# Graph attention on eight cores: the last group's masks, copies, sums and normalising rearranged between VectorE, ScalarE and TensorE

## The chip, the cores and the metric

One Trainium2 chip, eight cores. The batch has 16 graphs; every core takes two of them, and no core waits for another. The metric is the device time of the slowest core in microseconds.

## The reference

Two graph layers with a residual and a layer norm each. What the change touches is the second, multi-head attention over the nodes of a graph with an adjacency mask, then a gate:

```python
    q = (x @ Wq.T).reshape(b, n, NH, DK)      # n = 512 nodes, 256 features, 8 heads of 32
    k = (x @ Wk.T).reshape(b, n, NH, DK)
    v = (x @ Wv.T).reshape(b, n, NH, DK)
    scores = jnp.einsum('bqhd,bkhd->bhqk', q, k) / jnp.sqrt(jnp.float32(DK))
    scores = jnp.where((adj != 0)[:, None, :, :], scores, -jnp.inf)
    attn = jax.nn.softmax(scores, axis=-1)
    c = jnp.einsum('bhqk,bkhd->bqhd', attn, v).reshape(b, n, h)
    gate = jax.nn.sigmoid(jnp.concatenate([c, x], axis=2) @ Wg.T + bg)
    y = gate * x + (1.0 - gate) * c
    x = layernorm(x + y)
```

A row of the adjacency without any edge gives no number in the reference; the kernel carries a flag for each row (`row_flag`, 1 or not a number) into the result.

## The kernel before

All engines run lists of instructions written out by hand, with semaphores between them; the order of each list is what sets the order of the work. A core has B = 2 graphs (n = 0, 1), and each graph's eight heads are two groups (g = 0, 1) of four, so there are four groups of heads in a row: (0,0), (0,1), (1,0), (1,1). Each has 16 score tiles of 128 keys by 512 queries; over all groups the tiles are numbered 0 to 63. The last group (1,1) has tiles 48 to 63, and the group in front of it, (1,0), is called the third.

For a score tile TensorE multiplies K by Q into a PSUM bank (`st_scores`, L524), and the bank must hold the mask first. The mask comes in one of three ways (`st_mask`): by a product of the identity and the bf16 mask on TensorE (L515), by a copy of ScalarE (tiles in `PLACED`, L861), or by a copy of VectorE (tiles in `PLACED_BY_DVE`, L1067). In the last group the tiles take turns on two banks, so the mask of a tile can be placed once the exponential of the tile two before it is done. ScalarE takes the exponential out of PSUM into `probs` (L875). The order of the tiles in a group is such that key blocks 0 and 1 are complete after 6 and 8 tiles, block 2 after 12 and block 3 after 16. `attend_values` (L543) multiplies a complete key block with the values into `av_ps`, four times for a group; for the first block of a group `av_ps` must have been copied away.

The denominators: GpSimd adds the key blocks of `probs` together (L1327, `add_to_first`), in the last group GpSimd adds the second block and VectorE the third (L1112, `add_third_to_first`). Then `row_sums` on TensorE (L552) sums over the keys into `misc_ps`. VectorE finishes a group (`finish_group`): transpose of the sums (L1088), reciprocal (L1094), transpose back (L1099), and two products with the copied values, one for each half of the nodes (L1105). ScalarE's `copy_group` (L883) has copied `av_ps` into `cT` before.

The gate: `gate_c` (L586) and `gate_x` (L579) on TensorE add the gate's two inputs into PSUM, ScalarE takes the tanh (L889), VectorE mixes (L1128, L1133, `mix`), TensorE transposes the result (L601, L608), VectorE takes mean and variance (L1139, L1143), GpSimd takes the inverse root of the variance, and ScalarE and VectorE write the normalised result (L895, L1161), which SyncE stores in four transfers of 256 KB. Mixing and normalising of graph 0 lie inside the last group; those of graph 1 are the end of the kernel.

On TensorE the last group reads, in order: tiles 48 and 49, the last value product of the third group, four gate products of graph 0, tiles 50 to 53 with a gate product behind each, tiles 54 and 55 with a part of graph 1's `gate_x` behind each, the first value product of the last group, tiles 56 and 57 likewise, the third group's `row_sums`, tiles 58 and 59, a value product, tiles 60 to 63 with graph 0's transposes and a value product among them, the last `row_sums`, the last value product, and the gate of graph 1 (group by group, both halves of each).

On VectorE it reads: `flag_rows` of both graphs, the halved bias, `mix` of graph 0 (both halves), `finish_group(1, 0)`, `add_third_to_first(1, 1)`, statistics of graph 0, `finish_group(1, 1)`, `mix` of graph 1, its statistics and normalising.

## Time and profile before

| | before |
|---|---|
| median of three runs | 153.6 us (153.60 to 153.61) |
| profiled execution, device time | 153.72 us |
| its span on core 3, the slowest | 151.9 us |
| spans of the other cores | 148.2 to 150.7 us |
| busy: TensorE, VectorE, ScalarE, GpSimd | 93%, 75%, 53%, 58% of the span |
| granted TensorE clock, core 3 | 0.995 |
| DMA over the span | 15.49 MB, mean 102 GB/s |

The span runs from the first to the last instruction of the core; the device time has 1.8 us more around it. Times in the views are microseconds from the start of the span. A busy share says how long an engine had an instruction in work, and pipelined matmuls count as busy to their modelled ends, so which engine sets the time is read from the chain of waits. In a timeline row, the text in brackets at the end is the idle time before the instruction and what ended it.

### The profile page before, as it was taken

How to read it: one execution, taken by the hardware profiler on the slowest of the kernel's cores; microseconds unless marked ns; L12 is line 12 of the kernel's file. 1: busy time of each engine (PE TensorE's matmuls, PEld its weight loads, DVE VectorE, ACT ScalarE, POOL GpSimd, SP SyncE). 2: the span in 40 equal slices, each digit the busy share in tenths (PEclk: the TensorE clock that was granted, in tenths of full speed). 3: DMA queues.
4: the chain of work that ended last, by engine and by line, in shares of the span. 5: the costliest groups of instructions: out<-in, count | busy, mean ns of one | idle time of the engine just before them, and what ended most of it. 6: DMA issues, size and time to landing. Idle time of an engine off the chain costs nothing.

```text
span 151.9 us, 2382 instructions; the slowest of 8 cores (148.2 to 151.9 us)
## 1 busy us (share of the span) xinstructions
PE 141.9 (93%) x769; PEld 95.1 (63%) x769; DVE 114.2 (75%) x302; ACT 81.3 (53%) x159; POOL 87.5 (58%) x98
## 2 busy tenths in 40 slices
PE   7999999999999999998999999989999999999840
PEld 7798998988768778673423543344465666354730
DVE  0185868778988999989626999599859709598591
ACT  3123779430635326556666973975736397554811
POOL 3301478014145950000799999999999943987430
PEclk9999999999999999999999999999999999999997
DMA  3799999600047996049405860000000000000404
GB/s 77 165 334 309 323 310 282 223 5 0 0 106 163 209 209 150 1 101 209 113 1 145 201 144 6 2 0 0 1 1 6 0 0 0 0 6 0 138 0 138
DMA packets 10050, 15.49 MB, mean 102 GB/s; under 512 B 1333, under 2 KB 3637, under 8 KB 10038
## 3 DMA queue, kind: packets, MB, share of 16 engines
q1 hardware_dynamic: 10038, 15.34, 38.0%
q8 instruction: 6, 0.10, 0.3%
q14 instruction: 6, 0.05, 0.1%
HBM read 7.87 MB, written 1.05 MB: 59 GB/s over the span
## 4 chain that ended last, share of the span: by engine, by line
PE 77%; DVE 9%; ACT 6%; SPq 3%; DMA 2%; issue 1%; POOLq 0%; POOL 0%; DVEq 0%; ACTq 0%
PE s_ps L487 10%; PE av_ps L543 9%; PE st_ps L524 6%; PE st_ps L626 6%; PE st_ps L515 4%; PE s_ps L439 4%; DVE s_ps L1061 4%; PE misc_ps L552 3%; PE work_ps L449 3%; SPq L318 3%; PE s_ps L586 2%; PE misc_ps L439 2%; PE s_ps L419 2%; PE work_ps L396 2%; PE st_ps L396 2%; PE work_ps L467 2%
## 5 line engine op out<-in xcount | busy, mean ns | idle before, releaser
L1327 POOL TENSOR_TENSOR probs<-probs 128x512 f32<-128x512 f32 x40 | 50.3, 1288 | 23.2 <-PE av_ps L543 22.3
L1061 DVE CUSTOM_DVE_ANT_0 s_ps<-s_ps,mask_q 128x512 f32<-128x512 f32 x64 | 44.1, 702 | 6.6 <-PE s_ps L487 6.3
L875 ACT ACTIVATE probs<-st_ps 128x512 f32<-128x512 f32 x50 | 28.7, 600 | 21.8 <-PE st_ps L524 14.7
L487 PE MATMUL s_ps<-k_stack,q_stack 96*128 96x512 f32 x64 | 27.2, 430 | 1.6 <-DVE row_max L1061 1.1
L524 PE MATMUL st_ps<-q_stack,k_stack 98*128 98x512 f32 x50 | 26.0, 534 | 0.1
L487 PEld LDWEIGHTS s_ps<-k_stack,q_stack 96*128 96x128 f32 x64 | 11.9, 188 | 15.5 <-DVE row_max L1061 10.3
L543 PE MATMUL av_ps<-probs,v 128*32 128x512 f32 x128 | 17.1, 604 | 0.0
L515 PE MATMUL st_ps<-mask_k,ident_bf 128*128 128x512 bf16 x33 | 12.8, 388 | 0.5 <-ACT xs L841 0.3
L524 PEld LDWEIGHTS st_ps<-q_stack,k_stack 98*128 98x128 f32 x50 | 9.7, 195 | 4.1 <-ACT st_ps L861 1.7
L626 PE MATMUL st_ps<-ones_row 128*128 128x128 f32 x38 | 8.8, 429 | 1.1 <-DVE minus_half L1165 1.1
L515 PEld LDWEIGHTS st_ps<-mask_k,ident_bf 128*128 128x128 bf16 x33 | 3.2, 97 | 10.5 <-ACT probs L875 6.5
L875 ACT ACTIVATE probs<-work_ps 128x512 f32<-128x512 f32 x14 | 8.3, 592 | 2.7 <-PE work_ps L524 2.7
L1313 POOL TENSOR_SCALAR var<-mv 128x2 f32<-128x2 f32 x4 | 1.5, 381 | 13.7 <-DVE mv L1032 13.7
L626 PEld LDWEIGHTS st_ps<-ones_row 128*128 128x128 f32 x38 | 8.3, 331 | 1.7 <-DVE minus_half L1165 1.1
L1061 DVE DVE_READ_ACCUMULATOR2_ANT row_max<- 128x1 f32 x64 | 9.0, 141 | 0.0
L861 ACT CAST st_ps<-mask_k 128x512 f32<-128x512 bf16 x15 | 8.9, 592 | 0.2
L439 PE MATMUL s_ps<-wh,att 128*128 128x256 f32 x32 | 8.2, 379 | 0.0
L1345 POOL TENSOR_TENSOR mixing<-wh,y 128x256 f32<-128x256 f32 x8 | 7.8, 990 | 0.4 <-DVE y L1105 0.4
L1128 DVE SCALAR_TENSOR_TENSOR mixing<-mixing 128x256 f32<-128x256 f32 x8 | 3.3, 420 | 5.9 <-ACT mixing L889 5.9
L524 PE MATMUL work_ps<-q_stack,k_stack 98*128 98x512 f32 x14 | 7.3, 536 | 0.0
L1307 POOL TENSOR_TENSOR xs<-att,xs 128x512 fp32r<-128x512 f32 x2 | 2.5, 1282 | 8.3 <-ACT xs L806 8.3
L439 PEld LDWEIGHTS s_ps<-wh,att 128*128 128x128 f32 x32 | 6.1, 190 | 0.8
(217 smaller groups left out, 309.6 us busy)
## 6 DMA issues: line engine op xcount, KB each, us to landing
q_stack<-q_parts SPq DMA_DIRECT2D x24, 128.0 KB, 2.4
k_stack<-xs SPq DMA_DIRECT2D x24, 128.0 KB, 2.5
probs<-in_adjT SPq DMA_DIRECT2D x2, 1024.0 KB, 12.3
adj_in<-in_adj SPq DMA_DIRECT2D x2, 1024.0 KB, 14.4
att<-in_xT SPq DMA_DIRECT2D x2, 512.0 KB, 8.7
y<-in_x SPq DMA_DIRECT2D x2, 512.0 KB, 14.6
out_x<-out_sb SPq DMA_DIRECT2D x4, 256.0 KB, 2.2
w_in<-in_w SPq DMA_DIRECT2D x1, 256.0 KB, 3.4
```

Source lines behind the costliest of these rows:

```text
L396: last = pe.matmul(ps, w(ct), xx(ct), start=(ct == 0 and i == 0), stop=(ct == CT - 1 and i == 2))
L439: last = pe.matmul(h_ps[n][it // 2][:, (it % 2) * H:(it % 2) * H + H], att[:, n, jt, it * P:it * P + P], wh[:, n, jt, :], start=(jt == 0 a ...
L487: pe.matmul(s_ps[:, tile % 2, :], q_stack[0:96, n, s, qt * P:(qt + 1) * P], k_stack[0:96, n, s, :], start=True, stop=True).then_inc(s_read ...
L515: pe.matmul(st_ps_of(tile), ident_bf[:], mask_k[:, n, kt, :], start=True, stop=False, skip_group_check=True)
L524: pe.matmul(st_ps_of(tile), k_stack[0:98, n, s, kt * P:(kt + 1) * P], q_stack[0:98, n, s, :], start=False, stop=True, skip_group_check=Tru ...
L543: last = pe.matmul(av_ps[DK * h4:DK * h4 + DK, :], v[:, n, kt, DK * s:DK * s + DK], probs[:, buffer_of(n, g, kt), h4, :], start=(kt == 0), ...
L626: pe.matmul(st_ps[:, 1, 0:P], ones_row[:], ones_row[:], start=True, stop=True)
L861: act.copy(st_ps_of(tile), mask_k[:, tile // SCORES, ORDER[tile % S_TILES][0], :]).then_inc(mask_placed, 1)
L875: act.activation(probs[:, buffer_of(n, g, kt), h4, :], st_ps_of(tile), ACT.Exp, scale=SCALE).then_inc(probs_ready, 1)
L1061: dve.tensor_tensor_reduce(s_ps[:, tile % 2, :], s_ps[:, tile % 2, :], mask_q[:, n, i % NT, :], 1.0, 2 * MASKED, ALU.add, ALU.max, row_max ...
L1327: last = pool.tensor_tensor(probs[:, first, h4], probs[:, first, h4], probs[:, other, h4], ALU.add)
L1345: pool.tensor_tensor(diff[n][:, g, cols], x1T[n][:, g, cols], cT[n][:, g, cols], ALU.subtract).then_inc(diff_ready, 1)
```

## The change

It does the following, all in or behind the last group:

- VectorE places the masks of tiles 50, 51, 52, 54 and 56; TensorE's mask products for them go.
- VectorE, and no longer ScalarE, copies the third group's values out of `av_ps` (`copy_third_group`), between masks 51 and 52, and signals `av_copied_dve`.
- TensorE does `row_sums(1, 0)` behind tile 53 and its gate product, ahead of tile 54; before, behind tile 57.
- On VectorE `finish_group(1, 0)` stands between masks 52 and 54, ahead of `mix(0, 0)`; mask 56 stands between the two halves of `mix`.
- `finish_last_group` takes the place of `finish_group(1, 1)`: no copy of the last values by ScalarE; the transpose back and the product are done by halves, and the product reads `av_ps` directly.
- The gate products of graph 1 go by halves: both groups of the first half, then both of the second.
- For graph 0 VectorE multiplies mean and flag (`flag_mean(0, half)`); on GpSimd three of five small steps for a half remain, and ScalarE scales with `rstd1`.

```diff
--- before.py
+++ after.py
-PLACED_BY_DVE = (20, 26, 30, 31, 36, 42)
+PLACED_BY_DVE = (20, 26, 30, 31, 36, 42, 50, 51, 52, 54, 56)
+LAST = GROUPS * B - 1
...
-                if kt == 0 and u:
+                if kt == 0 and GROUPS * n + g == LAST:
+                    pe.wait_ge(av_copied_dve, 1)
+                elif kt == 0 and u:
                     pe.wait_ge(av_copied, GROUPS * n + g)
...
             for i in range(4):
                 st_tile(1, 1, i + 2)
                 gate_c(0, 1, i // CT, i % CT)
+            row_sums(1, 0)
             for i in range(6, 8):
                 st_tile(1, 1, i)
                 gate_x(1, 0, i % CT)
...
                 gate_x(1, 1, i % CT)
-            row_sums(1, 0)
             for i in range(10, 12):
...
-            for g in range(GROUPS):
-                for half in range(2):
+            for half in range(2):
+                for g in range(GROUPS):
                     for ft in range(CT):
                         gate_c(1, g, half, ft)
...
-            exp_tiles(1, 1, 0)
-            copy_group(1, 0)
-            exp_tiles(1, 1, 4, 2)
+            exp_tiles(1, 1, 0, 6)
             act.wait_ge(bg_halved, 1)
             tanh_gate(0, 0)
             tanh_gate(0, 1)
             exp_tiles(1, 1, 6, 10)
-            copy_group(1, 1)
...
+            def copy_third_group():
+                dve.wait_ge(av_done, NT * LAST)
+                dve.tensor_copy(cT[1][:, 0, :], av_ps[:]).then_inc(av_copied_dve, 1)
+
+            def finish_last_group():
+                turn_sums(1, 1)
+                dve.wait_ge(sums_turned, LAST + 1)
+                dve.reciprocal(rec_by_node[:], sums_by_node[:].rearrange("p (b c) -> p b c", c=DK)[:, :, 0]
+                               ).then_inc(sums_inverted, 1)
+                dve.wait_ge(sums_inverted, LAST + 1)
+                blocks = N // DK // 2
+                for half in range(2):
+                    cols, here = slice(half * HN, half * HN + HN), slice(half * blocks, half * blocks + blocks)
+                    dve.transpose(rec[:, cols], rec_by_node[:, here, None].broadcast_to([P, blocks, DK])
+                                  ).then_inc(rec_ready, 1)
+                    dve.wait_ge(rec_ready, LAST + half + 1)
+                    dve.wait_ge(av_done, NT * (LAST + 1))
+                    dve.tensor_tensor(cT[1][:, 1, cols], av_ps[:, cols], rec[:, cols], ALU.mult).then_inc(c_ready, 1)
...
+            place_mask(50)
+            place_mask(51)
+            copy_third_group()
+            place_mask(52)
+            finish_group(1, 0)
+            place_mask(54)
             mix(0, 0)
+            place_mask(56)
             mix(0, 1)
-            finish_group(1, 0)
             add_third_to_first(1, 1)
-            mean_var1(0, 0)
-            mean_var1(0, 1)
-            finish_group(1, 1)
+            for half in range(2):
+                mean_var1(0, half)
+                flag_mean(0, half)
+            finish_last_group()
...
                 pool.wait_ge(rstd1_ready, done)
-                pool.wait_ge(row_flag_ready, n + 1)
-                pool.tensor_tensor(rstd1f[:, n, tiles], rstd1[:, n, tiles], row_flag[:, n, tiles], ALU.mult
-                                   ).then_inc(rstd1f_ready, 1)
-                pool.tensor_scalar(minus_mean[:, n, tiles], mv1[:, n, tiles, 0], -1.0, 1.0, ALU.mult, ALU.mult
-                                   ).then_inc(minus_mean_ready, 1)
                 pool.wait_ge(minus_mean_ready, done)
-                pool.wait_ge(rstd1f_ready, done)
-                pool.tensor_tensor(shift1[:, n, tiles], minus_mean[:, n, tiles], rstd1f[:, n, tiles], ALU.mult
-                                   ).then_inc(shift1_ready, 1)
+                pool.tensor_tensor(shift1[:, n, tiles], minus_mean[:, n, tiles], rstd1[:, n, tiles], ALU.mult
+                                   ).then_inc(shift1_ready_0, 1)
```

How this moves the instructions is seen on two engines. TensorE in the last group, from tile 52 to the first part of graph 1's gate, before:

```order
L515 MATMUL st_ps<-mask_k,ident_bf 128x512 [waits mask_k_made,probs_ready]
L524 MATMUL st_ps<-q_stack,k_stack 128x512 [waits max_rows_placed_7]
L586 MATMUL work_ps<-y,wgc 128x256 [waits c_ready]
L524 MATMUL st_ps<-q_stack,k_stack 128x512 [waits mask_placed]
L586 MATMUL work_ps<-y,wgc 128x256 [waits c_ready]
L515 MATMUL st_ps<-mask_k,ident_bf 128x512 [waits mask_k_made,probs_ready]
L524 MATMUL st_ps<-q_stack,k_stack 128x512
L579 MATMUL s_ps<-x_hi,wgx_hi 128x256 [waits max_lo_made]
```

and in the change:

```order
L526 MATMUL st_ps<-q_stack,k_stack 128x512 [waits max_rows_placed_7,mask_placed_dve]
L590 MATMUL work_ps<-y,wgc 128x256 [waits c_ready]
L526 MATMUL st_ps<-q_stack,k_stack 128x512 [waits mask_placed]
L590 MATMUL work_ps<-y,wgc 128x256 [waits c_ready]
L556 MATMUL misc_ps<-probs,ones_row 32x512 [waits probs_added,probs_ready,max_lo_made,sums_turned]
L556 MATMUL misc_ps<-probs,ones_row 32x512 x3
L526 MATMUL st_ps<-q_stack,k_stack 128x512 [waits mask_placed_dve]
L583 MATMUL s_ps<-x_hi,wgx_hi 128x256 [waits max_lo_made]
```

The mask products (L515, now L517) of tiles 52 and 54 are gone, the scores wait for `mask_placed_dve` instead, and the sums (`misc_ps`, L556) stand ahead of tile 54. VectorE from the halved bias to the addition of the third buffer, before:

```order
L1263 TENSOR_SCALAR half_bg<-half_bg 128x2 [waits bg_loaded]
L1128 SCALAR_TENSOR_TENSOR mixing<-mixing 128x256 [waits tanh_ready,diff_ready]
L1133 SCALAR_TENSOR_TENSOR mixing<-mixing,wh 128x256 [waits gated]
...
L1088 STREAM_TRANSPOSE sums_by_node<-misc_ps 128x512 [waits sums_ready]
L1094 RECIPROCAL rec_by_node<-sums_by_node 128x16 [waits sums_turned]
L1099 STREAM_TRANSPOSE rec<-rec_by_node 128x512 [waits sums_inverted]
L1105 TENSOR_TENSOR y<-y,rec 128x256 [waits av_copied,rec_ready] x2
L1112 TENSOR_TENSOR probs<-probs 128x2048 [waits probs_added,probs_ready]
```

and in the change:

```order
L1290 TENSOR_SCALAR half_bg<-half_bg 128x2 [waits bg_loaded]
L1067 CAST st_ps<-mask_k 128x512 [waits probs_ready] x2
L1103 COPY y<-av_ps 128x512 [waits av_done]
L1067 CAST st_ps<-mask_k 128x512 [waits probs_ready]
L1088 STREAM_TRANSPOSE sums_by_node<-misc_ps 128x512 [waits sums_ready]
L1094 RECIPROCAL rec_by_node<-sums_by_node 128x16 [waits sums_turned]
L1099 STREAM_TRANSPOSE rec<-rec_by_node 128x512 [waits sums_inverted]
L1127 TENSOR_TENSOR y<-y,rec 128x256 [waits av_copied_dve,rec_ready] x2
L1067 CAST st_ps<-mask_k 128x512 [waits probs_ready]
L1150 SCALAR_TENSOR_TENSOR mixing<-mixing 128x256 [waits tanh_ready,diff_ready]
...
L1067 CAST st_ps<-mask_k 128x512 [waits probs_ready]
```

In the first piece six rows that repeat the mixing (L1128, L1133) are left out behind the first two, in the second three behind the first (L1150, L1155). The finishing of the third group (L1088 to L1105, now to L1127) stood behind all mixing of graph 0 and stands ahead of it, and ahead of the mask copies of tiles 54 and 56.

## Rows read from the trace of the kernel before

All are of core 3, the slowest, but for groups 1 and 8. In group 8 a row has the slice in us, its length, then for TensorE, its weight loads, VectorE, ScalarE and GpSimd the busy us with the number of instructions, the granted TensorE clock as a share of 2.4 GHz, the DMA share and GB/s.

**Rows 1.** View of the cores: span and mean granted TensorE clock.

```profile
core 3: 151.9 us, clock 0.995
...
core 5: 150.7 us, clock 0.982
```

**Rows 2.** The page: the chain that ended last, by engine.

```profile
PE 77%; DVE 9%; ACT 6%; SPq 3%; DMA 2%; issue 1%; POOLq 0%; POOL 0%; DVEq 0%; ACTq 0%
```

**Rows 3.** Chain in order of time, last group: start us, length us, what.

```profile
120.48 0.21 PE st_ps L515
120.69 0.24 PE st_ps L524
...
121.86 0.61 ACT probs L875
...
124.14 0.39 PE st_ps L515
...
127.66 0.32 PE st_ps L515
...
129.89 1.00 PE misc_ps L552 x8
130.89 0.32 PE st_ps L515
...
136.58 1.92 PE misc_ps L552 x16
...
139.36 3.67 PE s_ps L586 x16
```

**Rows 4.** Timeline of VectorE: start us, us, engine, line, operation, out<-in, count.

```profile
120.66 0.16 DVE L1263 TENSOR_SCALAR half_bg<-half_bg 128x2 f32<-128x2 f32 x1
...
130.96 0.72 DVE L1088 STREAM_TRANSPOSE sums_by_node<-misc_ps 128x512 f32<-128x512 f32 x1 [1.61 <-PE misc_ps L552]
...
133.50 2.82 DVE L1112 TENSOR_TENSOR probs<-probs 128x2048 f32<-128x2048 f32 x1
...
138.56 0.72 DVE L1088 STREAM_TRANSPOSE sums_by_node<-misc_ps 128x512 f32<-128x512 f32 x1 [0.35 <-PE misc_ps L552]
...
145.19 0.43 DVE L1139 BATCH_NORM_STATS2 stats<-work_ps 128x6 f32<-128x256 f32 x1
...
146.27 0.16 DVE L1151 TENSOR_TENSOR mean_flagged<-mv,row_flag 128x2 f32<-128x2 f32 x1
```

**Rows 5.** Line 1067, VectorE's mask copies: ns min/median/max, first and last start.

```profile
L1067 DVE CAST st_ps<-mask_k x2: 732/732/732, 82.0 to 98.7; 128x512 f32<-128x512 bf16 x2
```

**Rows 6.** Timeline of TensorE: tile 53, its gate product, graph 1's transposes.

```profile
123.13 0.50 PE L524 MATMUL st_ps<-q_stack,k_stack 98*128 98x512 f32 x1
123.47 0.60 PE L586 MATMUL work_ps<-y,wgc 128*128 128x256 f32 x2
...
144.50 0.33 PE L601 MATMUL work_ps<-ident,mixing 128*128 128x128 f32 x1 [0.59 <-DVE mixing L1133]
```

**Rows 7.** Timeline of GpSimd: subtractions, the last group's addition, subtractions.

```profile
121.91 1.40 POOL L1345 TENSOR_TENSOR mixing<-wh,y 128x256 f32<-128x256 f32 x2
127.77 5.19 POOL L1327 TENSOR_TENSOR probs<-probs 128x512 f32<-128x512 f32 x4 [4.46 <-PE av_ps L543]
133.39 3.52 POOL L1345 TENSOR_TENSOR mixing<-wh,y 128x256 f32<-128x256 f32 x2 [0.43 <-DVE y L1105]
```

**Rows 8.** Slices of 1 us: core 0 (two rows), core 1 (one), core 3 (two).

```profile
142.00:143.00 1.00, 0.63 (x6) 0.44 (x4) 0.93 (x6) 0.00 (x0) 0.09 (x1) 1.00 0.00 0
...
145.00:146.00 1.00, 0.00 (x0) 0.00 (x0) 0.61 (x2) 0.56 (x1) 0.03 (x1) 0.57 0.21 73
...
14.00:15.00 1.00, 1.00 (x6) 1.00 (x6) 1.00 (x4) 0.29 (x1) 1.00 (x2) 0.50 1.01 240
...
146.00:147.00 1.00, 0.05 (x1) 0.00 (x0) 0.97 (x5) 0.00 (x0) 0.59 (x2) 1.00 0.00 0
...
150.00:151.00 1.00, 0.00 (x0) 0.00 (x0) 0.00 (x0) 0.00 (x0) 0.00 (x0) 0.62 0.76 259
```

More of the change, by code:

```diff
@@ L180, in gnn_kernel @@
         sum0, rsum0, var0, rstd0 = (per_node(name) for name in ("sum0", "rsum0", "var0", "rstd0"))
-        var1, rstd1, rstd1f = (per_node(name) for name in ("var1", "rstd1", "rstd1f"))
+        var1, rstd1 = (per_node(name) for name in ("var1", "rstd1"))
         minus_mean, shift1, mean_flagged = (per_node(name) for name in ("minus_mean", "shift1", "mean_flagged"))
@@ L267, in gnn_kernel @@
         av_copied = sem("av_copied")
+        av_copied_dve = sem("av_copied_dve")
         sums_ready = sem("sums_ready")
@@ L283, in gnn_kernel @@
         rstd1_ready = sem("rstd1_ready")
-        rstd1f_ready = sem("rstd1f_ready")
         minus_mean_ready = sem("minus_mean_ready")
@@ L287, in gnn_kernel @@
         shift1_ready = sem("shift1_ready")
+        shift1_ready_0 = sem("shift1_ready_0")
         out_ready = [[sem(f"out_ready_{n}_{j}") for j in range(2)] for n in range(B)]
@@ L892, in normalise_tiles @@
             def normalise_tiles(n, half, tiles):
-                act.wait_ge(shift1_ready, 2 * n + half + 1)
+                act.wait_ge(shift1_ready if n else shift1_ready_0, half + 1)
                 for tt in tiles:
                     last = act.activation(out_sb[:, n, tt, :], result_ps(n, tt), ACT.Identity,
-                                          bias=shift1[:, n, tt:tt + 1],
-                                          scale=(rstd1 if n else rstd1f)[:, n, tt:tt + 1])
+                                          bias=shift1[:, n, tt:tt + 1], scale=rstd1[:, n, tt:tt + 1])
                 last.then_inc(out_ready[n][half], 1)
@@ L1103, in normalise_group @@
                 dve.wait_ge(rec_ready, GROUPS * n + g + 1)
-                dve.wait_ge(av_copied, GROUPS * n + g + 1)
+                if n:
+                    dve.wait_ge(av_copied_dve, 1)
+                else:
+                    dve.wait_ge(av_copied, g + 1)
                 dve.tensor_tensor(cT[n][:, g, cols], cT[n][:, g, cols], rec[:, cols], ALU.mult).then_inc(c_ready, 1)
@@ L1144, in mean_var1, with flag_mean @@
                 last.then_inc(mv1_ready, 1)
-            def flag_mean(half):
+            def flag_mean(n, half):
                 tiles = slice(2 * half, 2 * half + 2)
-                dve.wait_ge(mv1_ready, 2 + half + 1)
+                dve.wait_ge(mv1_ready, 2 * n + half + 1)
                 dve.wait_ge(row_flag_ready, 2)
-                dve.tensor_tensor(mean_flagged[:, 1, tiles], mv1[:, 1, tiles, 0], row_flag[:, 1, tiles], ALU.mult
-                                  ).then_inc(mean_flagged_ready, 1)
+                if n:
+                    dve.tensor_tensor(mean_flagged[:, 1, tiles], mv1[:, 1, tiles, 0], row_flag[:, 1, tiles], ALU.mult
+                                      ).then_inc(mean_flagged_ready, 1)
+                else:
+                    dve.scalar_tensor_tensor(out=minus_mean[:, 0, tiles], in0=mv1[:, 0, tiles, 0], scalar=-1.0,
+                                             in1=row_flag[:, 0, tiles], op0=ALU.mult, op1=ALU.mult
+                                             ).then_inc(minus_mean_ready, 1)
             def normalise_half(half):
@@ L1274, in _ @@
                 mean_var1(1, half)
-                flag_mean(half)
+                flag_mean(1, half)
             for half in range(2):
```

## The prediction

> **What bounds the kernel now.** I read the view of the cores first, then the page's chain of waits, then the same chain in order of time for the last group, and last the timelines of the engines that meet there. Core 3 is the slowest, 151.9 us, and the next is 1.2 us behind it [rows 1]; the time is core 3's. Its chain is TensorE for 77%, VectorE for 9% [rows 2]. In the last group the chain runs on TensorE almost without a break: from 120.48 to 143.03 there is one stretch on ScalarE, from 121.86 to 124.14 [rows 3]. So two things follow. A mask product taken from TensorE gives its time back; a microsecond in which TensorE waits is a microsecond of the kernel. The profiled execution took 153.72 us (span 151.9 and 1.8 around it), the median of the runs is 153.60, so 0.12 below; I sum on the profiled one and take 0.12 off at the end.
>
> I name the score tiles of the last group by number, 48 to 63. In the chain the mask product of tile 50 is the row at 120.48, that of tile 54 the row at 124.14, that of tile 56 the row at 127.66; the sums of the third group are the row at 129.89, those of the last group the row at 136.58 [rows 3].
>
> **What the masks give.** Five mask products go: tiles 50, 51, 52, 54 and 56. On the chain one costs 0.21 at tile 50 [rows 3], and two more alike; tile 54's costs 0.39 because it begins after a wait. Tile 56's costs 0.32 but stands behind the value products, and with the scores' 0.24 makes 0.56; the scores alone would meet the break behind the value products themselves, so between 0.24 and 0.56, and I take 0.40: 0.16 saved. Together 1.18 us at most (3 x 0.21 + 0.39 + 0.16), if every mask is in place when TensorE comes.
>
> **Tiles 50 to 53: the masks come late.** VectorE ends its row flags and the halved bias at 120.82 [rows 4]. The first mask copy can start no sooner, at about 120.75 with the overlap of neighbours. A mask copy takes 0.73 [rows 5], so tile 50's is there at 121.5; TensorE wanted it at 120.48. After a mask that comes late the scores start 0.06 after it and last 0.50 (mask of tile 53: the product starts at 123.13 and takes 0.50) [rows 6]. So tile 50 ends at 122.05, where it now ends at 120.93: 1.1 later. Then: the exponential of 50 (0.61 each, [rows 3]) ends at 122.7; VectorE has by then placed 51 (122.15) and copied the third group's values (a copy of this size out of PSUM I take at 0.7, the mask copy's 0.73 being the nearest row; bounds 0.5 and 1.0, and it costs nothing while it stays under the exponential). Mask 52 starts at 122.75, is there at 123.5, its scores end at 124.05, the gate product behind it at 124.5 (two instructions, 0.43 of progress). Tile 53, whose mask ScalarE places, and its gate product end at 125.15. The gate product behind tile 53 now ends at 123.47 + 0.60 = 124.07 [rows 6]. **Term 1: +1.1 us**, with the three mask products already off. Bounds: 0.3 (if only tile 50 is late and the rest catches up) and 1.6.
>
> **The sums of the third group, moved forward.** This is the part that decides. TensorE now does these sums behind tile 57 and goes on at once with tile 58, which needs nothing from VectorE. In the change they stand ahead of tile 54. VectorE's order is: masks 50 and 51, the copy, mask 52, then the whole finishing of group three, and only then mask 54. The finishing waits for the sums, and TensorE's next instruction behind the sums is the score product of tile 54, which waits for that mask. So TensorE stands still for the whole finishing and one mask copy. From the rows: the sums end at 125.15 + 1.00 = 126.15; VectorE starts 0.07 later (130.96 after sums that ended at 130.89) and is through with the finishing 2.54 later, at 133.50 now [rows 3, 4], so at 128.76; the mask is there at 129.49; the scores end at 130.05. Idle on TensorE: 126.15 to 129.55, **3.4 us**. Tile 54 now ends at 124.77 (its mask at 124.14, 0.39, and scores of 0.24) [rows 3], so it comes 5.28 later. Queued behind this wait on TensorE are all later tiles, both gate products of the second graph's x and the value products; waiting for it beside them are ScalarE's exponentials and, through the first value product, GpSimd's addition.
>
> The cover that this turn-around has now is lost: at present TensorE works on tiles 58 to 61 while VectorE inverts the sums, and nobody waits.
>
> What comes off again further on: the 1.00 of the sums and the slower start behind them (mask of 58 costs 0.32 after them, 0.23 otherwise), 1.09; and tile 56's 0.16. TensorE alone would thus reach the last sums 5.28 - 1.25 = 4.03 later, at 140.61.
>
> **The other path to the last sums.** GpSimd's addition for the last group starts 0.11 after the first value product of that group (127.66 to 127.77) and lasts 5.19; VectorE's addition of the third buffer takes 2.82 [rows 3, 4, 7]. The value product ends 5.28 later, at 132.94. GpSimd is then through at 138.24 and VectorE at 141.1. Here 2.82 needs a word. It began 0.11 behind a pair of GpSimd subtractions that took 3.52, where such a pair takes 1.40 [rows 4, 7]: the pair stood still for 2.1, which is about VectorE's own work, and VectorE for the other 0.7, the first subtraction. In the change the subtractions are ready when the addition ends, so they start first again and I keep 2.82. The Trainium skill (SBUF — State Buffer, section on the two separate sides) says that two such operations take a shared pair of ports exclusively and that whoever starts first holds it for its whole instruction. The trace agrees, by the 2.1 and the 0.7; by that rule the path would be 0.7 shorter only if VectorE came first, and TensorE's 140.61 would then bind. VectorE must also be through with eight mixing steps and mask 56 by 138.24; from 129.49 it has 8.7 us for these nine instructions, and would need nearly 1 us for each to be late. So the last sums start at 141.15 instead of 136.58. **Term 2: with term 1 in it, +4.57** at the start of the last sums; 4.03 is the lower bound.
>
> **The end.** I count from the end E of the third-buffer addition (now 136.32). Now the statistics of the last graph start at E + 8.87 [rows 4]. In the change VectorE has the statistics of both halves first (1.9 us, through at 138.21 now, that is 138.56 less the idle 0.35) and two flag steps, 0.2 each by the row at 146.27 [rows 4]: free at E + 2.3, when the sums are done too (E + 1.98). Transpose and reciprocal take 1.04 of the finishing's 2.54 (0.72 is the transpose), half of the second transpose 0.4 and one of the two products 0.4: the first half of the values is there at E + 4.2. TensorE needs it at E + 3.8 (value product 0.86, four gate instructions at 3.67/16 each [rows 3]), so waits 0.4, and its twelve remaining gate instructions end at E + 7.1 (2.75, and 0.1 for the restart). From gates to statistics are 2.16 now, of them 0.59 in a wait on the mixing [rows 6], which by then is over: E + 8.67. **Term 3: -0.2** (bounds -0.8, if the halves really overlap, and +0.3, if the wait on the mixing stays). What ScalarE loses (two copies) and GpSimd loses (three small steps a half) lies beside this and I give it nothing: its cover is the gate products, and if that went, the normalising of graph one would show in front of ScalarE's last tanh.
>
> Sum: 153.72 + 4.57 - 0.2 = 158.1, less 0.12: **158.0 us**.
>
> **The rivals.** *A, the clock falls in the new gap.* TensorE's granted clock has two levels, 2.4 and 1.2 GHz. On core 0 the last matmul ended at 142.63 and the clock was at the lower level for most of 145 to 146 (mean 0.57), so it fell some 2.5 us later; a gap of 3.4 us can be enough. On core 1 it stood at 1.2 GHz for about 3.4 us while TensorE worked: 13 to 16 at 0.50, one of those three rows is shown, with 0.95 in the slice before and 0.84 in the one after [rows 8]. Half of that is lost work, 1.7 at most; part of a low stretch would lie in the gap, so 1.6. On core 3 this gives 159.6; on another core it first eats that core's distance of 1.2 or more, and adds 0.4 at most. Against it: core 3 itself held the full clock until past 150 (mean 0.62 in that slice), some 4 us behind its last matmul at 146.05 [rows 8], and the gap is only a little longer than the shortest case. The Trainium skill (TensorE: Matmul & The Clock Gate, in the table on why this matters) likewise warns of idle gaps between bursts of matmuls; by it this rival is live, and core 0's row bears it out.
>
> *B, a smaller loss.* The early masks catch up, or the additions do not bind: 0.5 to 1.1 less, 156.9 to 157.5. For it: lower bounds above.
>
> *C, faster.* The masks' 1.18 us come through and no wait replaces them: 153.60 - 1.18 - 0.2 = 152.2. This takes that tile 54's mask is in place when the sums of group three are finished; it decides at that point alone, and break-even is a turn-around of sums to mask of under about 0.3 us where the rows give 3.3. Against it is the order of VectorE's instructions.
>
> *D, it does nothing measurable*, because gain and loss cancel or another core's path hides it. Every core has the same order, so I see no way.
>
> **The numbers.** Forecast (157.6 to 158.6) 0.57, A 0.24, B 0.12, C 0.05, D 0.02. The range 156.7 to 159.8 holds the forecast, A and most of B. Against 0.2%, about what a measurement of this kernel can tell from no change: faster 0.05 (C), same 0.02 (D), slower 0.93.
>
> **What would show it.** Right: TensorE's first score product behind the third group's sums has some 3.4 us of idle before it, released by VectorE's mask copy; VectorE's mask copy for tile 50 starts near 120.8; the last sums start near 141 and are released by VectorE's addition. A granted clock below 1 behind the gap shows A. The prediction is wrong if TensorE has no idle stretch over 2 us ahead of tile 54, or if the statistics of the last graph start less than 8.2 or over 9.3 behind E.

## The result, and the profile after

The changed kernel takes **159.02 us** in the median of its three runs (158.96 to 159.11), beside 153.61 for the kernel before on the same chip (153.60 to 154.11). The ratio, estimated over all of these runs, is 1.0346, 95% interval 1.0305 to 1.0386. It is 5.4 us slower. The forecast was 158.0, the range 156.7 to 159.8. (Left out of every median, range and ratio are executions in which two or more cores of a die had about 0.82 of the full clock throughout, and those over 1.5% above the fastest of the same kernel, where single cores stood at a lower mean clock: 157.05 and 157.44 us of the sums forward with the mixing first, 163.15 of the gap put into the kernel before, 161.15 of tile 54's mask back on TensorE, and 154.26 of the last experiment.)

In the view of the cores (span, mean granted TensorE clock) the slowest core is now core 2, where it was core 3 [rows 1]:

```profile
core 2: 157.2 us, clock 0.987
...
core 6: 152.1 us, clock 0.998
core 7: 156.8 us, clock 0.969
```

Seven of eight cores lie between 153.7 and 157.2, and their clock is 0.968 to 0.987. Core 6 alone has 0.998, and it is also the fastest, by 1.6. In the kernel before the means were 0.982 to 0.998. That is a first hint that the clock takes part; the mean alone does not say where. The page's chain of waits by engine, to be laid beside [rows 2]:

```profile
PE 63%; DVE 20%; ACT 5%; issue 4%; POOL 3%; DMA 2%; POOLq 0%; DVEq 0%; ACTq 0%
```

TensorE had 77% of the chain and VectorE 9%. The end is now set by VectorE for long stretches, and the timeline of TensorE on core 2 tells where (in brackets the idle before a row, and what ended it):

```profile
118.32 1.99 PE L590 MATMUL work_ps<-y,wgc 128*128 128x256 f32 x8
121.32 0.50 PE L526 MATMUL st_ps<-q_stack,k_stack 98*128 98x512 f32 x1 [1.00 <-DVE st_ps L1067]
...
123.32 0.50 PE L526 MATMUL st_ps<-q_stack,k_stack 98*128 98x512 f32 x1 [0.40 <-DVE st_ps L1067]
...
124.85 1.06 PE L556 MATMUL misc_ps<-probs,ones_row 128*32 128x512 f32 x8
129.19 0.67 PE L526 MATMUL st_ps<-q_stack,k_stack 98*128 98x512 f32 x1 [3.27 <-DVE st_ps L1067]
...
142.32 1.92 PE L556 MATMUL misc_ps<-probs,ones_row 128*32 128x512 f32 x16 [0.52 <-DVE probs L1134]
...
145.04 4.12 PE L590 MATMUL s_ps<-y,wgc 128*128 128x256 f32 x16
```

Tile 50 waits 1.00 for its mask and tile 52 waits 0.40. Then, behind the sums of the third group (124.85), tile 54 waits 3.27. All three are released by VectorE's mask copy, L1067. VectorE's timeline over the same stretch shows what it does meanwhile:

```profile
120.58 1.27 DVE L1067 CAST st_ps<-mask_k 128x512 f32<-128x512 bf16 x2
121.77 0.68 DVE L1103 COPY y<-av_ps 128x512 f32<-128x512 f32 x1
122.57 0.69 DVE L1067 CAST st_ps<-mask_k 128x512 f32<-128x512 bf16 x1
125.98 0.72 DVE L1088 STREAM_TRANSPOSE sums_by_node<-misc_ps 128x512 f32<-128x512 f32 x1 [2.72 <-PE misc_ps L556]
...
127.77 0.76 DVE L1127 TENSOR_TENSOR y<-y,rec 128x256 f32<-128x256 f32 x2
128.45 0.69 DVE L1067 CAST st_ps<-mask_k 128x512 f32<-128x512 bf16 x1
129.04 0.42 DVE L1150 SCALAR_TENSOR_TENSOR mixing<-mixing 128x256 f32<-128x256 f32 x1
...
132.47 0.42 DVE L1155 SCALAR_TENSOR_TENSOR mixing<-mixing,wh 128x256 f32<-128x256 f32 x1
...
139.34 2.73 DVE L1134 TENSOR_TENSOR probs<-probs 128x2048 f32<-128x2048 f32 x1 [6.44 <-POOL probs L1361]
...
150.53 0.43 DVE L1161 BATCH_NORM_STATS2 stats<-work_ps 128x6 f32<-128x256 f32 x1
```

VectorE is idle for 2.72 us until the sums end, finishes group three from 125.98 to 128.5, and only then places tile 54's mask. TensorE, which could have used the mask at 125.9, waits for all of it. The same three idles stand on every core within 0.1.

The clock is in the slices of 1 us of core 2 (columns as in [rows 8]):

```profile
128.00:129.00 1.00, 0.00 (x0) 0.00 (x0) 1.00 (x3) 0.00 (x0) 0.00 (x0) 1.00 0.00 0
129.00:130.00 1.00, 0.81 (x3) 0.72 (x4) 0.97 (x4) 0.11 (x1) 0.00 (x0) 0.68 0.00 0
...
131.00:132.00 1.00, 1.00 (x4) 0.81 (x4) 0.97 (x3) 0.00 (x0) 0.00 (x0) 0.50 0.00 0
...
133.00:134.00 1.00, 1.00 (x10) 0.16 (x8) 0.00 (x0) 0.27 (x1) 0.00 (x0) 1.00 0.00 0
```

The clock falls just as TensorE comes back to work and stays at 1.2 GHz (0.50) until 132.8. TensorE is busy all that time and gets about half as far. On core 6 it does not fall, though the idle is the same:

```profile
114.66 1.99 PE L590 MATMUL work_ps<-y,wgc 128*128 128x256 f32 x8
...
125.53 0.50 PE L526 MATMUL st_ps<-q_stack,k_stack 98*128 98x512 f32 x1 [3.27 <-DVE st_ps L1067]
...
137.19 1.07 PE L556 MATMUL misc_ps<-probs,ones_row 128*32 128x512 f32 x8 [0.59 <-DVE probs L1134]
```

Cores start the last group at different times, so I compare by two distances from a common point, the start of the first gate product of the last group (the x8 row at 118.32 above): to the start of the last sums, and to the end of the span. In the kernel before, on core 3, that first product is this row, and the last sums start at 136.58 [rows 3]:

```profile
118.49 1.99 PE L586 MATMUL work_ps<-y,wgc 128*128 128x256 f32 x8
```

| | TensorE's clock behind the gap | to the last sums | to the end | last sums to end |
|---|---|---|---|---|
| before, all cores | no gap | 18.1 | 33.4 to 34.1 | 15.3 on core 3 |
| after, core 6 | holds | 22.53 | 37.44 | 14.91 |
| after, seven cores | falls | 23.8 to 25.0 | 38.7 to 39.8 | 14.9 on core 2 |

So waits alone cost 4.43 up to the last sums, the end gives back 0.4, and the clock adds 1.3 to 2.5 on a core where it falls.

### The profile page after: what moved, and what is told of

It reads as the page before. It is cut to its first block, busy times and chain, and to the rows that moved or that the text cites. A ratio compares the mean times of both kernels' runs of the same rounds, so it can differ in the third digit from the quotient of the medians.

```text
span 157.2 us, 2371 instructions; the slowest of 8 cores (152.1 to 157.2 us)
## 1 busy us (share of the span) xinstructions
PE 142.4 (91%) x764; PEld 95.7 (61%) x764; DVE 117.0 (74%) x311; ACT 80.7 (51%) x157; POOL 86.5 (55%) x94
## 4 chain that ended last, share of the span: by engine, by line
PE 63%; DVE 20%; ACT 5%; issue 4%; POOL 3%; DMA 2%; POOLq 0%; DVEq 0%; ACTq 0%
PE s_ps L489 10%; PE st_ps L630 6%; PE st_ps L526 5%; PE av_ps L547 5%; PE work_ps L451 5%; PE s_ps L441 4%; DVE s_ps L1061 4%; PE st_ps L517 3%; POOL probs L1361 2%; PE misc_ps L441 2%; PE s_ps L421 2%; PE misc_ps L556 2%; PE work_ps L398 2%; PE st_ps L398 2%; ACT probs L879 2%
## 5 line engine op out<-in xcount | busy, mean ns | idle before, releaser
L517 PE MATMUL st_ps<-mask_k,ident_bf 128*128 128x512 bf16 x28 | 11.2, 399 | 0.5 <-ACT xs L845 0.3
L517 PEld LDWEIGHTS st_ps<-mask_k,ident_bf 128*128 128x128 bf16 x28 | 2.8, 98 | 8.3 <-ACT probs L879 5.3
L1134 DVE TENSOR_TENSOR probs<-probs 128x2048 f32<-128x2048 f32 x1 | 2.7, 2728 | 6.4 <-POOL probs L1361 6.4
```

The costliest lines, as they stand in the source:

```text
L517: pe.matmul(st_ps_of(tile), ident_bf[:], mask_k[:, n, kt, :], start=True, stop=False, skip_group_check=True)
```

## The experiments

Two questions had to be told apart: do the waits alone make the time forecast, 158.0, with the clock on top; and does it come from the order of sums, finishing and mask, or from moving five masks at all. A diff is against the changed kernel where nothing else is said. "To the last sums" and "to the end" are the two distances of the table above.

**The gap filled.** Twelve products whose result nobody reads stand between the third group's sums and tile 54. They keep TensorE busy; the waits for VectorE stay.

```diff
             row_sums(1, 0)
+            for _ in range(12):
+                pe.matmul(s_ps[:, 1, :], minus_ident[:], x1_hi[:, 1, 0, :], start=True, stop=True)
             for i in range(6, 8):
```

> The changed kernel with 12 matmuls of 128x512 on TensorE between the third group's sums and tile 54, into a bank that nothing reads before it is started afresh (about 2.8 us of work in the gap of 3.3). Their results are not used. Theory (the part of the loss beyond the waits is a granted clock that falls because of the gap): the mask of tile 54 comes at the same time, the clock stays at 2.4 GHz on all cores behind it, from the first gate product to the end 37.4 us on every core, 157.7 us. Rival (the clock falls for another reason, or the rest is not the clock): some cores still show 0.5 behind the gap and the time stays at 159.0. Second rival (the filling itself delays tile 54): over 159.

Measured: 157.74 and 158.36 us, ratio 1.0281 (1.0231 to 1.0331). The timeline of TensorE on core 2:

```profile
125.93 3.03 PE L778 MATMUL s_ps<-x_hi,minus_ident 128*128 128x512 f32 x12
129.27 0.50 PE L526 MATMUL st_ps<-q_stack,k_stack 98*128 98x512 f32 x1 [0.31 <-DVE st_ps L1069]
...
140.94 1.92 PE L556 MATMUL misc_ps<-probs,ones_row 128*32 128x512 f32 x16 [0.58 <-DVE probs L1136]
```

Tile 54 comes as late as in the changed kernel, but no core has a slice at the lower clock behind it as long as TensorE works, and on all eight the last sums come at 22.5 to 22.6. To the end it is 37.4 to 38.1, where 37.4 was expected on every core. The mean of the two runs is 158.05: what the forecast gave for the waits alone. The missing 1.0 up to 159.02 is what the clock costs the whole chip. Two runs are few for that difference, but the distances on the cores, 22.5 to 22.6 against 23.8 to 25.0, do not overlap.

**The gap put into the kernel before.** If the waits make the loss, then the order alone must make it there, without the other four masks, the copy and the new end. The edit is against the kernel before.

```diff
-PLACED_BY_DVE = (20, 26, 30, 31, 36, 42)
+PLACED_BY_DVE = (20, 26, 30, 31, 36, 42, 54)
...
+            row_sums(1, 0)
             for i in range(6, 8):
...
-            row_sums(1, 0)
...
+            finish_group(1, 0)
+            place_mask(54)
             mix(0, 0)
             mix(0, 1)
-            finish_group(1, 0)
```

> The reverse test, on the kernel before: only the third group's sums moved ahead of tile 54, its finishing ahead of the mixing, and tile 54's mask placed by VectorE behind that finishing. Nothing else of the change is in it. Theory: these three together are enough for the loss: TensorE idle 3.2 us ahead of tile 54, last sums 21.4 us after the first gate product of the group (18.1 before), 157.0 where the clock holds, and up to 158.5 where it falls on the slowest core. Rival (the loss needs the late masks of tiles 50 to 52 or the new end as well): under 155.

Measured: 158.22 and 158.60 us beside 153.68 to 154.74 for the kernel before; with two runs there is no interval. On core 2:

```profile
116.59 1.99 PE L586 MATMUL work_ps<-y,wgc 128*128 128x256 f32 x8
...
126.44 0.50 PE L524 MATMUL st_ps<-q_stack,k_stack 98*128 98x512 f32 x1 [3.27 <-DVE st_ps L1067]
...
138.04 1.92 PE L552 MATMUL misc_ps<-probs,ones_row 128*32 128x512 f32 x16 [0.41 <-DVE probs L1112]
```

The idle of 3.27 is there on every core. Core 2 kept its clock: last sums at 138.04 - 116.59 = 21.45. On the seven others the clock fell, 22.8 to 24.2. So this order is enough for most of the loss, 3.3 of the 4.4 us on a core that keeps its clock; the other 1.1 goes with the late masks of tiles 50 and 52, whose idles are absent here.

**Only tile 54's mask back to TensorE.** `place_mask(54)` and 54 in `PLACED_BY_DVE` go; sums and finishing stay where the change has them.

> The changed kernel with tile 54's mask given back to TensorE, one line of VectorE's list gone. The smallest undoing of the gap. Theory: no idle ahead of tile 54, but then GpSimd's addition starts while VectorE mixes graph 0; the mixing steps last up to 1.5 us under it, mask 56 is queued behind the first four, so TensorE waits 2 to 3 us at tile 56 and perhaps again at graph 0's transposes, and the time is 157 to 160. Rival (the mask of 54 was all): 154.

Measured: 157.50 to 157.68, ratio 1.0233 (1.0189 to 1.0276). The wait ahead of tile 54 is gone and another takes its place at tile 56. TensorE and then VectorE, on core 2:

```profile
130.35 0.80 PE L526 MATMUL st_ps<-q_stack,k_stack 98*128 98x512 f32 x1 [2.34 <-DVE st_ps L1067]
```

```profile
127.88 0.42 DVE L1150 SCALAR_TENSOR_TENSOR mixing<-mixing 128x256 f32<-128x256 f32 x1
128.33 1.37 DVE L1155 SCALAR_TENSOR_TENSOR mixing<-mixing,wh 128x256 f32<-128x256 f32 x1
129.62 0.68 DVE L1067 CAST st_ps<-mask_k 128x512 f32<-128x512 bf16 x1
```

Mask 56 is placed behind the finishing and half the mixing, and a mixing step takes 1.37 instead of 0.42 once GpSimd's addition has begun (128.12 on this core). On the five cores that kept their clock the last sums come at 21.1, where the changed kernel has 22.53: some 3.0 of the 4.4 us remain. The clock fell on three cores, among them the two slowest.

**Masks ahead of the finishing.** If only mask 54 stood wrong, this order should give the time back.

```diff
             place_mask(52)
-            finish_group(1, 0)
             place_mask(54)
-            mix(0, 0)
+            finish_group(1, 0)
             place_mask(56)
+            mix(0, 0)
             mix(0, 1)
```

> The changed kernel with one thing moved on VectorE: the mask copy of tile 54 stands ahead of the third group's finishing and the one of tile 56 right behind it, ahead of the mixing of graph 0. Theory (TensorE stands still because mask 54 is queued behind a finishing that waits for sums which TensorE has just done): the idle of 3.3 us ahead of tile 54 goes to under 0.2, no core's clock falls there, the last sums start about 0.9 later than before after the first gate product of the group (19.0 against 18.1 us), 154.1 us. Rival 1 (the loss is in VectorE's added work as a whole, or in the order of sums and finishing, whatever stands before the mask): stays at 157 or more. Rival 2 (a new wait at tile 56 takes the place): idle of 1 to 2 us there, 155.5.

**A miss.** Measured: 159.73 (159.39 to 160.07), ratio 1.0387 (1.0347 to 1.0427), no better than the changed kernel. The wait at tile 54 is gone. TensorE's next long idle stands at graph 0's transposes, 2.71 on every core; here on core 0:

```profile
137.38 1.12 PE L605 MATMUL work_ps<-ident,mixing 128*128 128x128 f32 x4 [2.71 <-DVE mixing L1155]
```

It waits for the mixing. The clock fell there on seven cores. On core 5, which kept it, the last sums come at 137.98 - 116.32 = 21.66, 0.9 sooner than in the changed kernel; the clock takes that back elsewhere. VectorE on core 0, and GpSimd behind it:

```profile
129.01 0.42 DVE L1150 SCALAR_TENSOR_TENSOR mixing<-mixing 128x256 f32<-128x256 f32 x1
129.46 1.42 DVE L1155 SCALAR_TENSOR_TENSOR mixing<-mixing,wh 128x256 f32<-128x256 f32 x1
130.80 1.50 DVE L1150 SCALAR_TENSOR_TENSOR mixing<-mixing 128x256 f32<-128x256 f32 x1
```

```profile
129.31 5.54 POOL L1361 TENSOR_TENSOR probs<-probs 128x512 f32<-128x512 f32 x4 [6.19 <-PE av_ps L547]
```

The step that starts before GpSimd's addition takes 0.42; the next four take 1.39 to 1.50, about one of its four additions (5.54/4 = 1.39) each, and the two after them 0.83 and 0.94. Without the gap the addition starts sooner after the value product and the mixing comes under it. In the changed kernel all eight mixing steps start ahead of the addition, on every core, and cost 0.42 each. So the gap had hidden a second conflict. The Trainium skill (SBUF — State Buffer, section "SBUF: two separate sides") says that of a VectorE instruction with two SBUF inputs and a GpSimd instruction that reads SBUF the one that starts first holds the shared pair of ports for its whole length, and the other is blocked. The trace agrees: 0.42 before, 1.39 to 1.50 behind the addition's start, while in the experiment before this one the mask copy at 129.62, with one input, still takes 0.68. My expectation had left this out, though I had used the same conflict for the 2.82 of the addition.

**Sums forward, but the mixing first.** This tells whether the sums' place itself costs. VectorE's order is masks 50 and 51, the copy, masks 52 and 54, half the mixing, mask 56, the other half, and the finishing last.

```diff
             place_mask(52)
-            finish_group(1, 0)
             place_mask(54)
             mix(0, 0)
             place_mask(56)
             mix(0, 1)
+            finish_group(1, 0)
```

> The changed kernel, sums forward, with VectorE's order mask 50, 51, copy, 52, 54, mix, 56, mix and the finishing of the third group behind all of it. It differs from the kernel with the masks ahead in that the mixing runs before GpSimd's addition and not under it. Theory (there the eight mixing steps lasted up to 1.5 us each under the addition, TensorE waited 2.7 us for them and the clock fell): mixing steps 0.42 each but for the last, no wait over 0.3 us at graph 0's transposes, no fall of the clock, last sums at 19.3, 154.3 us. Rival (having the sums forward is itself what costs): 157 or more.

Measured: 153.79 to 154.78, ratio 1.0058 (1.0032 to 1.0085). The sums are as far forward as in the changed kernel; one call on VectorE has moved, and 4.4 of the 5.4 us are back. On core 0, VectorE and then TensorE:

```profile
129.20 0.42 DVE L1155 SCALAR_TENSOR_TENSOR mixing<-mixing,wh 128x256 f32<-128x256 f32 x1
...
131.32 2.44 DVE L1127 TENSOR_TENSOR y<-y,rec 128x256 f32<-128x256 f32 x2
```

```profile
138.00 1.92 PE L556 MATMUL misc_ps<-probs,ones_row 128*32 128x512 f32 x16 [0.91 <-DVE probs L1134]
```

The last step of the mixing starts before GpSimd's addition (129.53), and all take 0.41 to 0.43. Now the two products of the finishing come under the addition, 2.44 instead of 0.76, but no one waits for them at once. The last sums come at 138.00 - 118.52 = 19.48, 1.4 behind those of before. The idles at tiles 50 and 52 (0.98 and 0.40) and the 0.91 here make 2.3, less what the mask products gave back. Seven of the eight cores have this distance, 19.47 to 19.50. Core 3 has 138.10 - 116.92 = 21.18, and it is the slowest core of this run: its clock fell although no idle on it was longer than 1.08 since the first gate product. TensorE at tile 52, and the slices of 1 us (columns as in [rows 8]):

```profile
121.99 0.60 PE L526 MATMUL st_ps<-q_stack,k_stack 98*128 98x512 f32 x1 [0.40 <-DVE st_ps L1067]
```

```profile
122.00:123.00 1.00, 1.00 (x4) 0.81 (x4) 0.00 (x0) 0.79 (x2) 0.00 (x0) 0.62 0.00 0
123.00:124.00 1.00, 1.00 (x4) 0.82 (x3) 0.69 (x1) 0.32 (x2) 0.00 (x0) 0.50 0.00 0
```

The expectation had no fall here. Six of the traced kernels have these two early idles on all eight cores, and on this one core in 48 the clock fell behind them, so what set it off is not shown.

**Sums back behind tile 57**, with VectorE in the order of the experiment just told.

```diff
             for i in range(4):
                 st_tile(1, 1, i + 2)
                 gate_c(0, 1, i // CT, i % CT)
-            row_sums(1, 0)
             for i in range(6, 8):
...
+            row_sums(1, 0)
             for i in range(10, 12):
```

> The changed kernel with the third group's sums back behind tile 57 and VectorE's order mask 50, 51, copy, 52, 54, mix, 56, mix, finishing. The masks, the copy and the end stay as changed. Theory: no gap of 3.3 us; what is left are the late masks at tiles 50 and 52 (1.0 and 0.4 us idle) and perhaps 0.4 at tile 54; 154.2 us. Rival (VectorE's masks save their 1.2 us and the late ones cost nothing, since TensorE catches up): 152.5. Rival (the loss is in the end of the kernel): 157 or more.

One run, 154.43, so no interval; its place against the kernel before is not settled by it. In the trace TensorE waits 0.99 at tile 50, 0.39 at 52 and 0.32 at 54, the last sums come at 137.76 - 118.44 = 19.32 on core 0, and the ends at 34.2 to 35.0. What is left goes with the early masks; having the sums forward costs the last sums 0.2 at most (19.48 against 19.32).

**The same with the row flags behind the masks** (bias, then mask 52, flags, mask 54, flags).

> The kernel with the sums back (all five masks by VectorE) and only the row flags moved behind masks 50 to 52 and 54. Theory of term 1 (the masks are late because the row flags, slowed by GpSimd, stand ahead of them): the idle of 1.0 us at tile 50 goes, tiles 52 and 54 still wait about 0.3 each since exponential, mask copy and scores follow one another there, last sums at 18.1 us, 153.2 us. Rival (the masks are late because the copy itself is slow or waits for the exponentials): idle at tile 50 stays and the time is that of the kernel with the sums back.

Measured: 153.04 and 153.17, no interval. TensorE at tile 52 on core 7, and VectorE's mask for it:

```profile
122.14 0.50 PE L526 MATMUL st_ps<-q_stack,k_stack 98*128 98x512 f32 x1 [0.40 <-DVE st_ps L1067]
```

```profile
121.40 0.69 DVE L1067 CAST st_ps<-mask_k 128x512 f32<-128x512 bf16 x1 [0.71 <-ACT probs L879]
```

The idle at tile 50 is gone; 0.40 at 52 and 0.31 at 54 stay, and the last sums come at 136.48 - 118.42 = 18.06. So the 1.00 came from the flags standing ahead of mask 50; the 0.40 is tile 52's own: VectorE is free here and waits 0.71 for ScalarE's exponential before it may place that mask, and the product waits for exponential and copy one after the other.

**The new end alone.** Everything up to the end is as before; only the last group's normalising by halves, the gate products by halves and the small steps are changed.

> Only the end of the change: the last group's finishing by halves straight from PSUM, gate products by halves, VectorE's mean times flag for graph 0. Masks 50 to 56 by TensorE, ScalarE's copy of the third group and the sums stand as before. Theory (term 3 of the prediction, -0.2; the one core of the changed kernel whose clock held gives -0.4 for the stretch from the last sums to the end): 153.2 us, same to slightly faster. Rival (the halves overlap fully): 152.8. Rival (the statistics of graph 0, now ahead of the last transpose with their flag steps, delay it, and the split costs more than it hides): 153.9.

Measured: 151.97 to 154.07, ratio 0.996 (0.991 to 1.0009): inconclusive against the 0.2% sought. In the trace the wait of 0.59 on the mixing [rows 6] is gone, and the distance to the end is 32.9 to 33.6 over the cores, median 33.4, where the kernel before has a median of 33.46. The end gives a few tenths at most.

**What was good in it, together.** VectorE places only masks 50 and 51, ahead of the row flags, and copies the third group's values there; TensorE keeps masks 52, 54 and 56, and the sums stay behind tile 57. The new end stays.

```diff
-PLACED_BY_DVE = (20, 26, 30, 31, 36, 42, 50, 51, 52, 54, 56)
+PLACED_BY_DVE = (20, 26, 30, 31, 36, 42, 50, 51)
...
-            flag_rows(0)
-            flag_rows(1)
-            dve.wait_ge(bg_loaded, LDMA)
-            dve.tensor_scalar(half_bg[:], half_bg[:], 0.5, None, ALU.mult).then_inc(bg_halved, 1)
             place_mask(50)
             place_mask(51)
             copy_third_group()
-            place_mask(52)
+            dve.wait_ge(bg_loaded, LDMA)
+            dve.tensor_scalar(half_bg[:], half_bg[:], 0.5, None, ALU.mult).then_inc(bg_halved, 1)
+            flag_rows(0)
+            flag_rows(1)
+            mix(0, 0)
+            mix(0, 1)
             finish_group(1, 0)
-            place_mask(54)
-            mix(0, 0)
-            place_mask(56)
-            mix(0, 1)
```

(`row_sums(1, 0)` is moved as in the diff of the sums above.)

> The changed kernel with the sums back behind tile 57, only tiles 50 and 51 placed by VectorE and these two and the copy ahead of the row flags, masks 52, 54 and 56 by TensorE again, finishing of the third group behind the mixing of graph 0; the end as changed. Theory: masks 50 and 51 are there before TensorE comes, ScalarE is rid of the copy and its loop over two banks comes round sooner, so tile 54 comes 0.9 us earlier than before; the last sums start 17.2 us after the first gate product of the group (18.1 before), no idle over 0.3 us on TensorE ahead of them, and with the end's -0.3 152.4 us. Rival (VectorE or the exponentials bind there anyway): 153.3 as the end alone gives.

Measured: 151.89 to 152.94, ratio **0.9927** (0.9895 to 0.996), which beats both kernels; with the 154.26 counted in, the mean of the nine is 152.7, still below the 153.6 of the kernel before. How much of it is the masks, the copy or the new end is not told apart. On core 0, the slowest, VectorE has the two masks in place in time, and TensorE waits for nothing over 0.3 us up to the last sums:

```profile
118.15 1.29 DVE L1067 CAST st_ps<-mask_k 128x512 f32<-128x512 bf16 x2 [1.01 <-ACT probs L879]
```

```profile
120.21 0.59 PE L526 MATMUL st_ps<-q_stack,k_stack 98*128 98x512 f32 x1
...
135.97 1.92 PE L556 MATMUL misc_ps<-probs,ones_row 128*32 128x512 f32 x16
```

The last sums come at 135.97 - 118.56 = 17.4, 0.7 sooner than before.

## Why the prediction came out as it did

**The sign and the place: right.** TensorE stands ahead of tile 54 for 3.27 us (forecast 3.4), released by VectorE's mask copy, which stands behind the whole finishing. The gap put into the kernel before shows that this order alone makes such a loss, and the finishing moved behind the mixing, with all else left, takes 4.4 of 5.4 us away.

**Term 1: right in size, and its cause shown.** The gate product behind tile 53 ends at 124.93 on core 2 (124.33 + 0.60), 6.61 behind the start of the x8 row. Before, on core 3, it ended at 124.07, and that start is 118.49: 5.58. So +1.03, forecast +1.1. It goes with the idles 1.00 and 0.40, less what the mask products gave back; flags behind the masks removed the 1.00.

**Term 2: 4.57 forecast, 4.43 measured** on the core that kept its clock (22.53 against 18.1). Both paths come in as the sum had them: VectorE's addition took 2.73 (2.82 kept) and ends at 142.07 on core 2, and TensorE had 0.38 to 0.59 left to wait there on the eight cores. The 2.82 was rightly read as an addition held up by a subtraction: with tile 54's mask back on TensorE it starts alone and takes 2.29. What the mask products save, put at 1.18 at most, does not show in this kernel; the waits cover it.

**Term 3: -0.2 forecast, -0.4 measured** (14.91 against 15.3). On core 2 E, the end of VectorE's addition, is 139.34 + 2.73 = 142.07, and the statistics start at 150.53: E + 8.46, forecast E + 8.67. Its inner steps stand where they were put: the first half of the values is there at 146.25, E + 4.2, and the gate products end at 149.16, E + 7.1; their row of sixteen lasts 4.12 where it lasted 3.72 before, the wait of 0.4 that the sum had in it. From there to the statistics are 1.37 and not the 1.57 allowed. In a total this is within the spread; the new end alone was inconclusive.

**The copy priced at 0.7 took 0.68**, under the exponential, and cost nothing.

**The step that failed is the clock**, taken to hold in the likeliest case (158.0), with rival A at 0.24. A is what happened, on seven of eight cores; the result is above the forecast's 157.6 to 158.6, and the range holds it because A was in it. Two parts of its pricing were wrong. First, it was weighed by core 3 as the slowest core, which had held its clock long past its last product [rows 8]. But whether the clock falls differs from core to core and run to run, and the kernel's time is the latest of eight: it is enough that it falls on one. Nor is core 3 the slowest by its nature: in the runs of the kernel before, taken again for the experiments, the slowest core was now one, now another. The seven cores here say that it was the likely case, and so do the seven in the experiment on the kernel before. Second, the price: 1.6 on the slowest core, and 0.4 at most on others. On single cores it was 1.3 to 2.5 up to the last sums, the 2.5 on core 7, where the clock stayed down longer; on the chip, whose cores enter the last group at different times (114.66 on core 6, 118.32 on core 2), it was 1.0 (158.05 with the gap filled, 159.02 as it is). Rival A's 159.6 was thus 0.6 too high, and 158.0 was 1.0 too low.

**Rivals B, C and D fell.** B's catching-up did not occur: all three waits stand in full. C would have needed tile 54's mask in place when the sums were finished. The experiment that did place it there (masks ahead of the finishing) ran at 159.73, so C's rule was incomplete too: with the mask in place the mixing came under GpSimd's addition and made a wait of 2.71. I had noted that VectorE had 8.7 us for nine instructions and would have to need nearly 1 us each to be late. That holds in the changed kernel, where the mixing starts ahead of the addition, and not in its repairs, where a step takes up to 1.5.

## What to carry to other kernels

Where one engine asks another for a short round trip, put ahead of its answer only what it must have, and behind its question work that needs nothing from the answering engine: here a product waited 3.27 us for a mask that could have been placed earlier, because the other engine's queue had a finishing of 2.5 us ahead of it. Price an idle stretch of a few microseconds on TensorE with the clock on top, and on the latest of all cores rather than on the core that was slowest before. When a VectorE step with two inputs in SBUF is moved, look at what GpSimd does in the new place; 0.42 us became 1.5.

## What the chip showed that was not expected

- The clock fell on 7 of 8 cores behind an idle of 3.27 us (twice, in two kernels), on 7 of 8 with 2.71 at the transposes, on 3 of 8 with 2.34, and on none where the 3.27 were filled. On one core it fell with no idle over 1.08 in the last group. The same idle left it alone on the other cores of the same run. In the changed kernel it came back after 3.4 us on six cores, and after some 7 on core 7 (0.80 in the slice from 126, 0.79 in that from 133); with the gap put into the kernel before it took some 7 on three of the seven.
- On core 2 of the changed kernel the fall came as TensorE resumed, 0.68 in the slice in which it had 0.81 of work, so the low stretch lay almost wholly in work; on core 7 it began within the idle.
- Filling the idle with twelve products that nobody reads was worth about 1.0 us on the chip. As a remedy it is poor: taking the wait away is worth 4 to 5.
- Which core is slowest changes from run to run: core 2 in two runs of the changed kernel, cores 3 and 7 in the third. In the runs of the kernel before it changes as well.
